# Gated cross-attention block: when the first stacks are loaded, which bank the first scores use, and the order of the last attention periods and the first feed-forward batch

### What does this kernel compute?

```python
q, k, v = heads(layernorm(x) @ Wq.T + bq), heads(ctx @ Wk.T + bk), heads(ctx @ Wv.T + bv)
scores = einsum('bhqd,bhkd->bhqk', q, k) / 4 + relative_bias      # bias: 16 x 512 x 512
scores = where(key_padding_mask, scores, -inf)
out = einsum('bhqk,bhkd->bhqd', softmax(scores), v)
x = x + tanh(g_xattn) * (merge(out) @ Wo.T + bo)
P = layernorm(x) @ U1                                             # rank 64
x = x + tanh(g_ffn) * (gelu(P @ V1 + b1) @ U2 @ V2 + b2)          # 1024 wide
```

### What does the change do?

The query and key stacks of steps 0 and 1 are loaded in projection rounds 6 and 7 where they were loaded in rounds 5 and 6. The second head's bias is loaded in round 7 where it was in round 2; its seed and turned bias are loaded inside step 0 of the loop. The first 16 units of scores use four banks throughout, among them the bank of the values (O_BANK), and the memset of that bank is gone; the first turn of the maxima comes one unit earlier. At the end ScalarE makes the high parts of U1 and V1 and the last two seeds, which were VectorE's, and splits the values of the second batch inside the loop; VectorE's low parts and the output projections of batches 0 and 1 stand at other places in their queues.

```diff
--- before.py
+++ after.py
@@ -59,10 +59,11 @@
 POST = (0, 4, 1, 5, 2, 6, 3, 7)
 WARM_UP = 44
 FF_BANKS = (4, 5, 6, 2, 3)
-EARLY = 12
+LENT = 4
 SLOTS = (0, 2, 1, 3)
 N_CONSTS = 6
 LATE_SEED = UNITS - AHEAD + 3
+LATE_SEEDS = 5
 
 
 def flamingo_kernel(nc, x, ctx_t, mask, g_xattn, g_ffn, rel_bias, bias_t, Wq, bq, Wk, bk, Wv, bv, Wo, bo,
@@ -168,7 +169,6 @@
         ident_3_done = sem("ident_3_done")
         stacks_filled = sem("stacks_filled")
         ones_col = sem("ones_col")
-        bank_cleared = sem("bank_cleared")
         weights_in = [sem(f"weights_in{w}") for w in range(4)]
         biases_in = sem("biases_in")
         consts_in = sem("consts_in")
@@ -287,8 +287,11 @@
             return 4 * (h // 2) + 2 + h % 2
 
         def score_bank(j):
-            if j < 2 * EARLY:
-                return (0 if j // 2 % 2 else 2) + j % 2
+
+            if j < 2 * AHEAD and j // 2 % 2 == 0:
+                return (2, T_BANK if j < 2 * LENT else O_BANK)[j % 2]
+            if j < 2 * AHEAD:
+                return j % 2
             return j % S_BANKS
 
         def last_user(i):
@@ -659,17 +662,13 @@
                         act.dma_start(raw_odd[:, t], bias_tv[1][:, t]).then_inc(raw_in[1], 16)
                 if i + 2 < B:
                     load_x(i + 2)
-                if i in (5, 6):
+                if i >= B - 2:
                     for z in range(2):
                         for u in range(2):
                             act.wait_ge(parts_stored[z][u], 16 * 2)
-                    load_stack(i - 5, 0)
+                    load_stack(i - (B - 2), 0)
                 if i + 1 < B:
                     ctx_parts(i + 1)
-                if i == 2:
-                    act.wait_ge(w_low, 4)
-                    for t in range(PIECES):
-                        act.dma_start(bias_q[:, 1, t], bias_v[1][:, t]).then_inc(bias_in[1][t], 16)
                 if i == 0:
                     weight_high(3, 3)
                     act.wait_ge(gates_in, 32)
@@ -679,9 +678,13 @@
                 if i == 0:
                     act.wait_ge(bq_scaled, 1)
                 copy_values(i)
-                if i in (5, 6):
-                    load_stack(i - 5, 1)
+                if i >= B - 2:
+                    load_stack(i - (B - 2), 1)
                 high_part(1, i)
+                if i == B - 1:
+                    act.wait_ge(w_low, 4)
+                    for t in range(PIECES):
+                        act.dma_start(bias_q[:, 1, t], bias_v[1][:, t]).then_inc(bias_in[1][t], 16)
                 if i + 2 < B:
                     act.wait_ge(ctx_low, i + 1)
                     load_ctx(i + 2)
@@ -710,8 +713,10 @@
                 if e + 3 < STEPS and r < 4:
                     load_key_stack(e + 3, r)
                 h = even if e % 4 == 3 else odd - 2
-                if e % 4 in (0, 3) and 1 < h < H and r < 4:
+                if e % 4 in (0, 3) and 0 < h < H and r < 4:
                     load_turn(h, r)
+                if e == 0 and r in (1, 2):
+                    load_seed(1, r - 1)
                 if even < H:
                     if e % 4 == 0 and r >= 4:
                         load_raw((even, odd)[r // 6], r % 2)
@@ -754,6 +759,14 @@
                     ins = nc.scalar.activation(n_h[:, j, :], n_in[:, 0, j, :], ACT.Identity, bias=bv_col[:, j:j + 1])
                 ins.then_inc(n_high, 1)
 
+            def split_values(i):
+                u = i % 2
+                act.wait_ge(n_loaded[u], FIRST_LOADS + VALUE_LOADS * (i // 2))
+                act.wait_ge(proj_done, i)
+                for j in range(J):
+                    ins = nc.scalar.activation(n_h[:, j, :], n_in[:, u, j, :], ACT.Identity, bias=bv_col[:, j:j + 1])
+                ins.then_inc(n_high, 1)
+
             act.wait_ge(qk_low[1], B)
             for u in range(2):
                 act.wait_ge(parts_stored[1][u], 16 * (B // 2))
@@ -765,26 +778,20 @@
             for s in range(2):
                 load_stack(2, s)
             seed(1)
-            for t in range(SPLIT):
-                load_seed(1, t)
-            for c in range(TT):
-                load_turn(1, c)
             for n in range(UNITS):
                 exponentials(n)
-                if n % 2 and n + 2 < LATE_SEED:
+                if n % 2 and n + 2 < UNITS and not LATE_SEED <= n + 2 < LATE_SEED + 2 * LATE_SEEDS:
                     seed(n + 2)
                 load_ahead(n // 8, n % 8)
-                if n == UNITS - 8:
+                if n == UNITS - 9:
+                    act.wait_ge(ranks_in, 64)
+                    copy(u1_h[:, :, :], u1_raw)
+                    copy(v1_h, v1_raw).then_inc(ffn_high, 1)
+                if n == UNITS - 7:
                     first_values()
+                if n == UNITS - 5:
+                    split_values(1)
             nc.scalar.activation(unused[:, :], gates[:, :], ACT.Gelu_apprx_tanh)
-
-            def split_values(i):
-                u = i % 2
-                act.wait_ge(n_loaded[u], FIRST_LOADS + VALUE_LOADS * (i // 2))
-                act.wait_ge(proj_done, i)
-                for j in range(J):
-                    ins = nc.scalar.activation(n_h[:, j, :], n_in[:, u, j, :], ACT.Identity, bias=bv_col[:, j:j + 1])
-                ins.then_inc(n_high, 1)
 
             def narrow(i):
                 for j in range(J):
@@ -795,7 +802,6 @@
                 act.wait_ge(rank_done, i + 1)
                 copy(pT[:, :], ps[:, 6, :]).then_inc(rank_high, 1)
 
-            split_values(1)
             narrow(0)
             narrow_rank(0)
             split_values(2)
@@ -958,10 +964,8 @@
             dve.wait_ge(qk_low[0], B)
             for i in range(2, AHEAD):
                 bias_scores(i)
-                if i == 9:
+                if i == 8:
                     turn_m(0)
-                if i == 12:
-                    nc.vector.memset(ps[:, O_BANK, :], 0.0).then_inc(bank_cleared, 1)
             for w in range(PERIODS - 8):
                 for i in (2 * w + AHEAD, 2 * w + AHEAD + 1):
                     bias_scores(i)
@@ -980,11 +984,6 @@
                                                          in1=n_h[:, j, :].bitcast(F32), op0=ALU.add, op1=ALU.subtract)
                 ins.then_inc(n_low, 1)
 
-            def ffn_high_parts():
-                dve.wait_ge(ranks_in, 64)
-                nc.vector.tensor_copy(u1_h[:, :, :], u1_raw)
-                nc.vector.tensor_copy(v1_h, v1_raw).then_inc(ffn_high, 1)
-
             def ffn_low_parts():
                 dve.wait_ge(ffn_high, 1)
                 less(u1_l[:, :, :], u1_raw, u1_h[:, :, :])
@@ -1018,23 +1017,20 @@
             invert_sums(STEPS - 3)
             seed(LATE_SEED + 4)
             turn_values(STEPS - 3)
-            ffn_high_parts()
             seed(LATE_SEED + 6)
-            ffn_low_parts()
             seed(LATE_SEED + 8)
             split_values(0)
-            seed(LATE_SEED + 10)
             read_values(STEPS - 2)
             invert_sums(STEPS - 2)
-            seed(LATE_SEED + 12)
+            ffn_low_parts()
             turn_values(STEPS - 2)
             residual(0)
             statistics(0, x1[:, 0], x1_done, 1, half_stats3, moments3)
+            split_values(1)
             roots(0, root3_done, rstd3)
             normalise(0, xn3, x1[:, 0], xn3_done)
             read_values(STEPS - 1)
             invert_sums(STEPS - 1)
-            split_values(1)
             turn_values(STEPS - 1)
             narrow(0)
             narrow_rank(0)
@@ -1157,10 +1153,11 @@
                 u = slot(e)
                 if n % 8 == 0:
                     pe.wait_ge(m_in[e % 2], M_LOADS * (e // 2 + 1))
-                if n % 2 and n < LATE_SEED:
-                    pe.wait_ge(seeded, n // 2 + 1)
-                if n % 2 and n >= LATE_SEED:
-                    pe.wait_ge(seeded_late, (n - LATE_SEED) // 2 + 1)
+                late_seeds = (n - LATE_SEED) // 2 + 1
+                if n % 2 and 1 <= late_seeds <= LATE_SEEDS:
+                    pe.wait_ge(seeded_late, late_seeds)
+                elif n % 2:
+                    pe.wait_ge(seeded, n // 2 + 1 - (LATE_SEEDS if late_seeds > LATE_SEEDS else 0))
                 for s in range(2):
                     at = SIDE * s
                     ins = nc.tensor.matmul(ps[:, T_BANK + 2 * (n % 2) + s, :], k_st[at:at + ROWS_T, u, pair, kt * P:(kt + 1) * P],
@@ -1190,18 +1187,20 @@
                     ins.then_inc(proj_done, 1)
 
             for i in range(2, AHEAD):
+                if i == LENT:
+                    pe.wait_ge(qk_low[1], B)
+                    pe.wait_ge(qk_low[0], B)
                 scores(i)
             pe.wait_ge(ident_3_done, 1)
-            pe.wait_ge(qk_low[1], B)
-            pe.wait_ge(qk_low[0], B)
             add_bias(0)
-            pe.wait_ge(bank_cleared, 1)
             pe.wait_ge(ones_col, 1)
             for w in range(PERIODS):
                 turned_scores(2 * w)
                 if 2 * w + AHEAD < UNITS:
```

(14 more changed lines are left out.)

### Where does the old version spend its time?

One profiled execution on the slowest core, in us unless ns is written; L12 is line 12 of the kernel. 1 busy time (PEld: TensorE's weight loads), 2 busy tenths in 40 slices (PEclk: granted clock), 3 DMA queues, 4 the chain that ended last, 5 costly groups with the idle time before them and its releaser, 6 DMA issues. The chain is left out here.

```text
span 682.7 us, 12617 instructions
## 1 busy us (share of the span) xinstructions
PE 621.8 (91%) x4188; PEld 286.7 (42%) x4188; DVE 524.5 (77%) x1459; ACT 506.3 (74%) x593; POOL 219.7 (32%) x292
## 2 busy tenths in 40 slices
PE   7869986699999999999999999999998879999997
PEld 7658872232333223333233333333232356666664
DVE  4736558789899899889899989999997766555552
ACT  4646651389998999899899999899898546555543
POOL 5541004026036027016125215225201224444430
PEclk9979997599999999999999999999999989999999
DMA  6678997467797787787677777777754131334101
GB/s 203 218 273 289 328 348 275 125 165 197 191 236 197 169 220 192 178 216 188 162 217 187 200 213 177 193 214 187 194 162 128 35 124 63 106 101 120 45 32 61
DMA packets 80560, 121.74 MB, mean 178 GB/s; under 512 B 21605, under 2 KB 35301, under 8 KB 80494
## 3 DMA queue, kind: packets, MB, share of 16 engines
q10 hardware_dynamic: 38336, 67.66, 36.6%
q1 hardware_dynamic: 42030, 53.24, 26.3%
q0 software_dynamic: 128, 0.03, 0.0%
HBM read 78.26 MB, written 29.88 MB: 158 GB/s over the span
## 5 line engine op out<-in xcount | busy, mean ns | idle before, releaser
L894 DVE CUSTOM_DVE_ANT_0 late<-ps,bias_q 128x512 f32<-128x512 f32 x512 | 329.7, 683 | 42.7 <-PE ps L1120 35.8
L740 ACT ACTIVATE p_sb<-ps 128x1024 f32<-128x1024 f32 x256 | 251.5, 1022 | 47.9 <-PE ps L1166 36.6
L1179 PE MATMUL ps<-p_sb,v_all 128*17 128x512 f32 x1024 | 136.9, 607 | 7.9 <-ACT p_sb L740 7.1
L1120 PE MATMUL ps<-k_st,q_st 49*128 49x512 f32 x512 | 129.6, 501 | 14.0 <-DVE mx L894 11.8
L581 ACT ACTIVATE ps<-seed_t 128x1024 f32<-128x1024 f32 x121 | 124.5, 1029 | 17.0 <-issue 11.3
L1166 PE MATMUL ps<-q_st,k_st 51*128 51x512 f32 x512 | 122.9, 476 | 13.8 <-ACT ps L581 6.2
L1120 PEld LDWEIGHTS ps<-k_st,q_st 49*128 49x128 f32 x512 | 50.3, 190 | 141.5 <-DVE mx L894 122.7
L1166 PEld LDWEIGHTS ps<-q_st,k_st 51*128 51x128 f32 x512 | 48.6, 187 | 85.8 <-issue 48.7
L1152 PE MATMUL ps<-turn,ident 96*32 96x512 bf16 x1024 | 80.9, 393 | 0.0
L503 POOL TENSOR_TENSOR o_turned<-o_turned,o_recip 128x256 f32<-128x256 f32 x32 | 20.3, 634 | 178.5 <-DVE o_recip L933 178.5
L806 ACT ACTIVATE hT<-ps,b_col 128x512 f32<-128x512 f32 x64 | 39.6, 689 | 17.4 <-PE ps L1234 17.3
(11 more groups left out here) (115 smaller groups left out, 882.2 us busy)
## 6 DMA issues: line engine op xcount, KB each, us to landing
bias_q<-xattn_relative_bias_dram ACTq DMA_DIRECT2D x60, 256.0 KB, 5.3
qk_parts_dram<-even_parts SPq DMA_DIRECT2D x8, 1024.0 KB, 6.0
k_st<-qk_parts_dram ACTq DMA_DIRECT2D x64, 128.0 KB, 3.0
seed_t<-in_bias_turned_dram ACTq DMA_DIRECT2D x32, 256.0 KB, 2.7
values_dram<-o_sb SPq DMA_DIRECT2D x32, 256.0 KB, 2.3
q_st<-qk_parts_dram SPq DMA_DIRECT2D x58, 128.0 KB, 3.9
turn<-late ACTq DMA_DIRECT2D x32, 192.0 KB, 3.6
turn<-parts_even ACTq DMA_DIRECT2D x28, 192.0 KB, 4.1
```

Of the source, the lines that this page charges most:

```text
L740: nc.scalar.activation(p_sb[:, n % RING], ps[:, bank:bank + 2, :], ACT.Exp).then_inc(exp_done, 1)
L894: nc.vector.tensor_tensor_reduce(out=t_sb[:, s, :], in0=ps[:, score_bank(j), :], in1=bias_q[:, h % 2, qt, :], scale=1.0, scalar=LOWEST, op ...
L1120: nc.tensor.matmul(ps[:, score_bank(2 * i + s), :], q_st[at:at + ROWS_S, u, pair, qt * P:(qt + 1) * P], k_st[at:at + ROWS_S, u, pair, :], ...
L1179: ins = nc.tensor.matmul(ps[VW * g:VW * g + VC, O_BANK, :], v_all[:, h, TT * b + kt, :], p_sb[:, ORDER.index((kt, pair)), s, :], start=(k ...
```

### How fast was the old version?

| | |
|---|---|
| median of 3 runs | 685.07 us (684.79 to 686.72) |
| the profiled execution's own time | 684.5 us |
| its span | 682.7 us |
| busy: PE, DVE, ACT, POOL | 621.8, 524.5, 506.3, 219.7 us |
| mean granted clock of TensorE | 0.957 |
| first exponential starts at | 129.53 us |
| first gelu starts at | 562.77 us |

### What did the forecast say?

Queue order, with no engine full, was taken to bound the stretches before and after the attention loop; in the loop three engines are nearly full. Gains 3.5 + 1.0 + 6.0 less 2.5 gave 8.0 us, so 677 us, range 671 to 682.5.

### Faster or slower?

New time over old: 0.9885, so faster.

The changed kernel took 678.17 us (median of four, 675.02 to 685.43) beside 684.93 us for the kernel before: ratio 0.9885, 95% interval 0.9846 to 0.9925. One execution, that of 685.43 us, lies over 1.5% above the fastest and is left out of the ratio; the other three have a median of 677.10 us. The kernel is faster by 1.15%, about 7.9 us.

What follows compares the result with a forecast made beforehand.

Steps and rivals of the forecast that it cites:

- A stall of about 3.5 us leaves the projections with the stacks moved one round: End of the projections: stack loads moved one batch on no longer delay ScalarE's last context copies; 3.5 us gained.
- 1.0 us from the memset, the earlier turn and the second head's bias load, said to move out of the projections: Ahead of the loop: needless 0.48 us clearing, plus perhaps 0.5 us from earlier maxima turn and moved bias load.
- 1.0 us lost to the issues in step 0: Loop's first step: the second head's bias issues, 2.87 us, move there from idle time; 1.0 us charged.
- So a loop that starts earlier should also end earlier: Attention loop: with TensorE, VectorE and ScalarE all nearly full, an earlier start should carry through to its end.
- 6.0 us at the end less 1.5 us for ScalarE's new work, 4.5 us: Attention-to-feed-forward handover: 2.7 (seed wait), 1.7 (low parts) and 1.6 us (half projection) gained; 1.5 us of ScalarE's work unhidden.
- The wait for the seed less ScalarE's new work (2.7 less 1.5 us): At the end: TensorE's 2.7 us idling for a seed goes; 1.5 us of ScalarE's added work stays unhidden.
- the low parts and the half projection behind it (3.3 us): At the end: second batch's low parts (1.7 us) and half a projection (1.6 us) move before the normalised tokens' turn.
- ScalarE as the longest queue and the head's gain lost to the stack issues, about 688 us: Rival: ScalarE's split waits for a whole projection, delaying exponentials, and stack issues meet the last batch; slower given 0.06.

### Why was the prediction right, and where a term was off?

The measured time has two causes of like size. Loading the first stacks one round later, lending the value bank to the first scores and moving the second head's loads into the loop starts the attention loop 6.1 us earlier (123.42 for 129.53 us), of which about 3 us are kept: with the head of the change alone (all that concerns the stretch up to the loop and the loads moved into its first step, the end as before) the kernel saves 0.72% (0.39% to 1.04%). Taking work out of the chain behind the last exponentials brings the feed-forward part 3.1 to 4.7 us nearer: with the end of the change alone (ScalarE's new work and the reordered queues, the head as before) the kernel saves 0.67% (0.38% to 0.96%). Together they give 678.17 us for 684.93 us; the forecast was 677 us.

- *A stall of about 3.5 us leaves the projections with the stacks moved one round.* Right in size: the copy of the last queries starts at 102.92 us for 106.64 us, 3.7 us. But it is the net of two: TensorE reached the end of the queries 5.35 us earlier (100.86 for 106.21 us), and the stack issues of the last round held the copy of the last keys for 3.74 us, for which VectorE idled 2.90 us. The forecast gave this second part no price and named it only as a way to a slower kernel.
- *1.0 us from the memset, the earlier turn and the second head's bias load, said to move out of the projections.* Mis-sized, and the bias load was misread: it moves from round 2 to round 7 and so stays in the projections, right ahead of the copy of the last queries. The first exponential gained 2.4 us beyond the 3.7 us. The step missed that the last four units ahead of the loop had gone through three banks, one pair of scores each 1.7 us, and that the lent bank brings them to 1.22 us. This gain also needs the second head's six loads out of the way: with these put back ahead of the loop, TensorE waited 1.71 us for the first maxima to come back from DRAM, and the first exponential came 2.1 us later.
- *1.0 us lost to the issues in step 0.* Mis-sized, and the wrong cause: 3.1 us were lost between the first exponential and unit 8 (lead over the kernel before 6.1, then 3.0 us; a unit is an eighth of a step of the loop, 256 in all). TensorE's granted clock was 0.50 from about 106 us to 140 us; before it was 0.50 from about 112 us to 139 us, so the earlier loop only ran longer at half clock. With unused transposes that kept the clock at 1.00 through the start of the loop, and the six issues still in it, unit 8 kept a lead of 6.1 us; with the six issues put back ahead of the loop, and no transposes, it kept 3.5 us. The Trainium skill has the same behaviour in "TensorE: Matmul & The Clock Gate", section "HAM oscillation — how this bites in real kernels": waits between bursts of matmuls make the clock fall back to half, and the burst that follows begins slow. This trace agrees: ahead of the loop TensorE idled 3.00 and 1.65 us before two score pairs (104.68 and 106.83 us), and from the second on it ran at 0.50.
- *So a loop that starts earlier should also end earlier.* Right for what was left at unit 8: the lead was 3.0 us there and 3.5 us at unit 246. That it came out no smaller owes something to luck: it was down to 2.5 us at unit 120 and rose to 4.3 us at unit 128, as the profiled execution of the kernel before fell to half clock there (at 334 us) and that of the changed kernel did not.
- *6.0 us at the end less 1.5 us for ScalarE's new work, 4.5 us.* Right in size: 4.7 us with the end alone, where the clock stayed at 1.00, and 3.1 us in the profiled execution of the whole change, where it fell to 0.50 at 543 us. The wait for the seed less ScalarE's new work (2.7 less 1.5 us) brought 1.3 us from unit 246 to the last pair of exponentials, in both; the low parts and the half projection behind it (3.3 us) brought 3.5 us with the end alone and 1.8 us in the whole change. The large high part, which took 2.85 us on VectorE, probably was slow for a reason that the forecast didn't name: GpSimd was adding the output bias at the same time, as its row in the timeline of the kernel before shows. Below it stands the copy on ScalarE in the changed kernel.

```profile
528.54 4.75 POOL L545 TENSOR_TENSOR x<-x,row_b 128x1024 f32<-128x1024 f32 x2
```

```profile
528.36 1.06 ACT L584 ACTIVATE v_parts<-ranks_raw 128x1024 fp32r<-128x1024 f32 x1
```

GpSimd's pair ended at 533.29 us and the copy of 1,024 numbers a partition, begun at 530.99 us, ended at 533.84 us. On ScalarE the same copy took 1.06 us at 528.36 us, with GpSimd's pair running as before (525.06 us, 4.71 us). The Trainium skill, "SBUF — State Buffer", section "SBUF: two separate sides", says that VectorE in some of its modes and GpSimd take turns at a port pair as under a lock, and that ScalarE never waits there; the rows fit both halves of that, though no run makes this copy on VectorE without GpSimd's pair beside it.

- *ScalarE as the longest queue and the head's gain lost to the stack issues, about 688 us.* It did not come, though each part left a trace: the stack issues took the 2.90 us named above, and ScalarE waited 2.35 us for the whole projection ahead of its split (row below), but the last pair of exponentials still started 4.8 us earlier than before (541.85 for 546.60 us).

```profile
537.70 1.34 ACT L767 ACTIVATE n_h<-n_in,bv_col 128x512 fp32r<-128x512 f32 x2 [2.35 <-PE ps L1062]
```

The two terms at the head were off in opposite directions (2.4 for 1.0 us gained, 3.1 for 1.0 us lost) and cancelled to within 0.7 us; the total was near for that reason too.

### What carries over to other kernels?

An earlier start of a loop is worth only what the clock lets through: look at the granted clock of the stretch that the earlier work moves into. Here TensorE had idled 3.00 and 1.65 us ahead of the loop, and some 16 us at the start of the loop ran at half clock. Loads whose data are needed late belong behind the last load that the present stage waits for, in the same queue, and away from the copies that the next stage waits for: here they still made VectorE idle 2.90 us. Count the banks that a run-ahead stage cycles through: a bank that is idle in that stage can take it from the pace of the round trip to that of the slower engine.

### What did the runs show of the hardware that was not expected?

The attention loop, with TensorE busy 95% of the time (341.97 of 360 us between 140 and 500 us before), can still fall to half clock in the middle. It did so in three of the seven profiled executions: in the kernel before at 334 us, with the head alone at 278 us, and, with unused transposes put ahead of the loop and into its first two periods, at 158, 222 and 488 us; the changed kernel and the other three stayed at 1.00 from 142 to 530 us. Each time TensorE had just waited: 1.01 busy us in a stretch of 2 us at 276 us with the head alone, 1.11 us at 156 us with the transposes, and in the kernel before, in these stretches:

```profile
332.00:334.00 2.00, 1.01 (x8) 0.34 (x10) 1.97 (x7) 1.93 (x3) 0.62 (x1) 0.92 1.02 229
334.00:336.00 2.00, 2.00 (x10) 0.29 (x2) 0.48 (x2) 1.97 (x3) 0.00 (x0) 0.50 0.92 135
336.00:338.00 2.00, 2.00 (x16) 0.63 (x14) 1.61 (x5) 0.52 (x2) 0.00 (x0) 0.72 0.46 145
```

But not every such wait was followed by a fall: with the end alone TensorE had 1.07 busy us from 332 to 334 us, and the clock stayed at 1.00. A fall lasted from about 3 us (334 to 337 us before) to about 14 us (158 to 172 us), with TensorE busy nearly throughout, and the leads show what it cost: about 1.5 us before, 2.6 us with the head alone, 4.8 us with the transposes. It may be part of the spread between executions of one kernel (679.09 to 691.85 us before, where the four fastest had mean clocks of 0.959 to 0.966 and the four slowest 0.951 to 0.955); each kernel has one trace, so this is not shown.

In four of the five falls the wait was one of 0.97 to 1.05 us for the bank that ScalarE fills with the seed, and about 3 to 4 us ahead of that seed a single DMA issue had taken 1.17 to 1.75 us of ScalarE's queue, where its neighbours took 0.3 to 0.7 us; the fifth was one of 1.34 us for maxima from DRAM. That the long issue makes TensorE wait was not tried.
